# A recurrent attention and expert block on eight cores: another static order of all engines, and the convolution taps kept with the constants

## What was changed

The 12 tap columns of each unit move out of the two projection buffers into the tile of constants, which is loaded once; a projection transfer no longer waits for the convolutions of two units before. The lists of steps of SyncE, TensorE, VectorE, ScalarE and GpSimd are replaced by others with the same steps. In SyncE's new list each weight transfer stands where its buffer comes free. TensorE's old list has the group of experts 0 in unit 0 and group 3 in unit 3; the new one has group 0 in unit 3 and group 3 in unit 6. In its middle TensorE begins a unit's projections of z and k up to two units ahead.

Of the diff, the taps, the starts of SyncE's list, the start, a stretch and the end of TensorE's list, and one stretch of ScalarE's list:

```diff
-WPC = 8 * P + 3 * TAPS
+WPC = 8 * P
...
-NCONST = P + 4 + 2 * HEADS + 1
+TAP_AT = P + 4 + 2 * HEADS + 1
+NCONST = TAP_AT + HEADS * 3 * TAPS
...
         def tap_of(u, n, j):
-            at = 8 * P + n * TAPS + j
-            return wpc[:, u % 2, at:at + 1]
+            at = TAP_AT + (u * 3 + n) * TAPS + j
+            return consts[:, at:at + 1]
...
                 for step in ("project_z", "project_k1", "project_v1", "project_q"):
                     after(sp, step, u - 2)
-                if h == 1:
-                    for step in ("conv_k3", "conv_v3", "conv_q3"):
-                        after(sp, step, u - 2)
-                cols = slice(0, 4 * P) if h == 0 else slice(4 * P, WPC)
+                cols = slice(h * 4 * P, (h + 1) * 4 * P)
                 sp.dma_start(wpc[:, u % 2, cols], wproj[u * P:(u + 1) * P, cols]).then_inc(d_wp[u % 2], 16)
...
-            load_projections(0, 1); load_prologue(); load_gate_up(0, 1); load_projections(0, 0); load_down(0)
-            load_down(1); load_projections(1, 0); load_gate_up(1, 1); load_projections(1, 1); load_down(2)
-            load_gate_up(0, 0); load_gate_up(2, 1); load_projections(2, 1); route_out(); load_projections(2, 0)
...
+            load_projections(0, 1); load_prologue(); load_projections(0, 0); load_out(0); load_projections(1, 0)
+            load_projections(2, 0); load_projections(1, 1); load_projections(2, 1); load_gate_up(0, 1)
+            load_projections(3, 0); load_out(1); load_projections(3, 1); load_gate_up(0, 0); load_projections(4, 1)
+            load_projections(4, 0); load_gate_up(1, 0); load_out(2); load_gate_up(1, 1); route_out()
+            load_projections(5, 1); load_projections(5, 0); load_gate_up(2, 0); load_out(3); load_down(0)
...
-            project_z(0, fresh=True); project_q(0); project_v(0, 0, ("plus_z", 0)); project_v(0, 1)
-            project_k(0, 0, ("gate_plus", 0)); project_k(0, 1); beta_mm(); route_turn()
-            expert_gate_up(0, 0, ("conv_k3", 0)); expert_gate_up(0, 1); norms(0); level(0, 0)
-            project_q(1, ("expert_hidden", 0), fresh=True); turn_v(0, ("conv_v3", 0)); shared_down(); level(0, 1)
-            inv_w(0, 1); level(0, 2); project_z(1, ("copy_v", 0)); level(0, 3); inv_t(0, 1)
-            project_v(1, 0, ("plus_z", 1)); project_v(1, 1); inv_w(0, 2); level(0, 4); inv_t(0, 2)
...
-            inv_w(15, 5); inv_t(15, 5); inv_x(15); turn_k(15, ("expert_hidden", 15)); inv_w(15, 6); expert_down(14)
-            inv_t(15, 6); solve(15, 0); turn_o(14); grow(15, 0); old(15, 1); solve(15, 1); expert_down(15)
-            grow(15, 1); out_project(14); old(15, 2); solve(15, 2); grow(15, 2); old(15, 3); solve(15, 3)
-            read_out(15); turn_o(15); out_project(15)
...
+            project_z(0, fresh=True); project_k(0, 0); project_k(0, 1); project_v(0, 0, ("plus_z", 0))
+            project_v(0, 1); beta_mm(); project_q(0, ("conv_k3", 0)); norms(0); route_turn(); level(0, 0)
+            project_z(1, ("conv_v3", 0), fresh=True); level(0, 1); shared_down(); inv_w(0, 1); level(0, 2)
+            project_k(1, 0, ("gate_plus", 0)); inv_t(0, 1); project_k(1, 1); inv_w(0, 2); turn_v(0, ("plus_z", 1))
+            inv_t(0, 2); level(0, 3); project_z(2, ("copy_v", 0), fresh=True); inv_w(0, 3)
+            project_q(1, ("conv_k3", 1)); inv_t(0, 3); level(0, 4); project_v(1, 0, ("plus_z", 2)); inv_w(0, 4)
...
+            solve(5, 2); inv_w(6, 3); grow(5, 2); level(6, 5); inv_t(6, 3); old(5, 3)
+            project_k(8, 0, ("gate_plus", 7)); solve(5, 3); project_k(8, 1); read_out(5); inv_w(6, 4); level(7, 0)
+            inv_t(6, 4); project_v(7, 0, ("plus_z", 8)); level(6, 6); inv_w(6, 5); project_v(7, 1); inv_t(6, 5)
+            inv_x(6); turn_o(5); turn_k(6, ("conv_k3", 8)); inv_w(6, 6); norms(7)
+            expert_gate_up(3, 0, ("copy_k", 6)); expert_gate_up(3, 1); level(7, 1); inv_t(6, 6); out_project(5)
...
+            solve(15, 0); expert_down(13); grow(15, 0); turn_o(14); old(15, 1); solve(15, 1)
+            expert_gate_up(14, 0, ("copy_k", 15)); grow(15, 1); expert_gate_up(14, 1); old(15, 2); solve(15, 2)
+            expert_gate_up(15, 0, ("expert_hidden", 14)); grow(15, 2); old(15, 3); expert_gate_up(15, 1)
+            solve(15, 3); read_out(15); out_project(14); expert_down(14); expert_down(15); turn_o(15)
+            out_project(15)
...
-            square(10); copy_x(9); quads(9, 1); copy_o(8); copy_w(9, 6); tap_q(11); log_n(10); half_n(10)
-            copy_u(9, 0); copy_v(10); copy_w(10, 1); gate_plus(11); plus_z(11); copy_u(9, 1); copy_w(10, 2)
-            exp_e(11); tail_e(11); copy_u(9, 2); gate_exp(10); copy_w(10, 3); tap_v(11); tap_k(11); copy_w(10, 4)
-            copy_u(9, 3); quads(10, 0); out_square(9); quads(10, 1); out_log(9); copy_w(10, 5); out_rms(9)
-            copy_k(10); silu_v(11); silu_kq(11); copy_x(10); square(11); expert_silu(10); copy_o(9); copy_w(10, 6)
-            log_n(11); half_n(11); tap_q(12); copy_u(10, 0); plus_z(12); gate_plus(12); copy_w(11, 1); exp_e(12)
...
+            copy_o(9); copy_x(10); log_n(11); half_n(11); copy_w(10, 6); expert_silu(7); copy_w(11, 1)
+            copy_u(10, 0); copy_k(10); silu_v(11); tap_q(12); copy_w(11, 2); copy_v(11); silu_kq(12); copy_u(10, 1)
+            gate_plus(12); copy_w(11, 3); square(12); copy_u(10, 2); plus_z(13); exp_e(13); tail_e(13); tap_k(13)
+            copy_u(10, 3); tap_v(12); out_square(10); copy_w(11, 4); gate_exp(12); out_log(10); out_rms(10)
+            copy_w(11, 5); copy_o(10); copy_x(11); quads(11, 0); log_n(12); half_n(12); quads(11, 1); copy_w(11, 6)
```

More of the change, by code:

```diff
@@ L725, in _ @@
[L725 to L734, removed]
@@ L1494, in route_copy @@
                 A(route_t, CHB[0:EXPERTS, P:P + TAIL], ACT.Copy).then_inc(sig("route_copy", 0), 1)
-            route_exp(); plus_z(0); tap_q(0); gate_plus(0); tap_v(0); exp_e(0); tap_k(0); tail_e(0); beta_sig()
-            silu_kq(0); square(0); shared_silu(); expert_silu(0); silu_v(0); route_copy(); log_n(0); gate_exp(0)
-            half_n(0); tap_q(1); shared_sig(); copy_v(0); copy_w(0, 1); plus_z(1); tap_v(1); gate_plus(1)
-            copy_w(0, 2); exp_e(1); tail_e(1); gate_exp(1); tap_k(1); copy_w(0, 3); silu_v(1); copy_w(0, 4)
@@ L1500, in _ @@
-            silu_kq(1); quads(0, 1); quads(0, 0); copy_w(0, 5); copy_k(0); square(1); copy_x(0); log_n(1); half_n(1)
-            tap_q(2); copy_w(0, 6); plus_z(2); copy_w(1, 1); copy_u(0, 0); gate_plus(2); copy_v(1); exp_e(2)
-            tap_v(2); copy_u(0, 1); copy_w(1, 2); tail_e(2); copy_u(0, 2); copy_w(1, 3); gate_exp(2); tap_k(2)
-            copy_w(1, 4); copy_u(0, 3); quads(1, 1); quads(1, 0); copy_w(1, 5); out_square(0); copy_k(1); out_log(0)
-            out_rms(0); silu_kq(2); copy_x(1); expert_silu(1); copy_o(0); square(2); copy_w(1, 6); silu_v(2)
@@ L1505, in _ @@
-            log_n(2); half_n(2); copy_u(1, 0); tap_q(3); plus_z(3); copy_w(2, 1); copy_v(2); copy_u(1, 1); tap_v(3)
-            gate_plus(3); copy_w(2, 2); exp_e(3); copy_u(1, 2); copy_w(2, 3); tail_e(3); tap_k(3); copy_w(2, 4)
-            quads(2, 0); copy_u(1, 3); quads(2, 1); copy_w(2, 5); out_square(1); copy_k(2); out_log(1); copy_x(2)
-            out_rms(1); silu_kq(3); square(3); expert_silu(2); copy_w(2, 6); copy_o(1); silu_v(3); log_n(3)
-            half_n(3); copy_u(2, 0); plus_z(4); tap_q(4); copy_w(3, 1); copy_v(3); gate_plus(4); copy_u(2, 1)
@@ L1510, in _ @@
-            tap_v(4); copy_w(3, 2); exp_e(4); copy_u(2, 2); tail_e(4); gate_exp(3); copy_w(3, 3); tap_k(4)
-            copy_w(3, 4); copy_u(2, 3); quads(3, 0); quads(3, 1); out_square(2); copy_w(3, 5); out_log(2); copy_k(3)
-            out_rms(2); silu_kq(4); copy_x(3); square(4); expert_silu(3); copy_o(2); copy_w(3, 6); silu_v(4)
-            log_n(4); half_n(4); copy_u(3, 0); plus_z(5); copy_w(4, 1); copy_v(4); copy_u(3, 1); tap_q(5); tap_v(5)
-            copy_w(4, 2); gate_plus(5); gate_exp(4); exp_e(5); tail_e(5); copy_u(3, 2); copy_w(4, 3); tap_k(5)
@@ L1515, in _ @@
-            copy_w(4, 4); quads(4, 1); copy_u(3, 3); copy_w(4, 5); quads(4, 0); out_square(3); copy_k(4); out_log(3)
-            out_rms(3); silu_kq(5); copy_x(4); square(5); expert_silu(4); copy_w(4, 6); silu_v(5); copy_o(3)
-            log_n(5); half_n(5); tap_q(6); copy_u(4, 0); plus_z(6); copy_w(5, 1); gate_plus(6); copy_v(5)
-            copy_u(4, 1); tap_v(6); copy_w(5, 2); exp_e(6); copy_u(4, 2); copy_w(5, 3); gate_exp(5); tap_k(6)
-            copy_w(5, 4); copy_u(4, 3); quads(5, 1); quads(5, 0); tail_e(6); copy_w(5, 5); out_square(4); copy_k(5)
@@ L1520, in _ @@
-            out_log(4); copy_x(5); out_rms(4); silu_kq(6); expert_silu(5); copy_o(4); square(6); copy_w(5, 6)
-            silu_v(6); log_n(6); half_n(6); copy_u(5, 0); tap_q(7); plus_z(7); copy_w(6, 1); copy_v(6); gate_plus(7)
-            copy_u(5, 1); tap_v(7); copy_w(6, 2); exp_e(7); tail_e(7); copy_u(5, 2); copy_w(6, 3); gate_exp(6)
```

(101 more changed lines are left out.)

623 lines of the change are left out of this document (311 added, 312 removed).

## The computation

```python
xn = layernorm(x)
q, k, v = [silu(causal_conv4(xn @ W, taps)) for W in (Wq, Wk, Wv)]   # 4 taps per channel
g = -exp(A_log) * softplus(xn @ Wfa @ Wfb + dt_bias)
beta = sigmoid(xn @ Wb)
q, k = l2norm(q) * D ** -0.5, l2norm(k)
for t in range(T):                       # per batch row and head
    S = S * exp(g[t])[:, None]
    S = S + outer(k[t], (v[t] - k[t] @ S) * beta[t])
    o[t] = q[t] @ S
s = (rmsnorm(o, o_norm_w) * sigmoid(xn @ Wga @ Wgb)) @ Wo
routed = sum over the 8 best experts: weight * (silu(xn @ gate) * (xn @ up)) @ down
out = x + s * silu(routed + sigmoid(xn @ sh_gate1) * shared_expert(xn))
```

## Baseline

| | us |
|---|---|
| median of 3 runs (lowest, highest) | 491.8 (490.2, 498.67) |
| the profiled execution's own time | 493.05 |
| its span on the slowest core (core 4) | 491.3 |
| spans of the 8 cores | 479.3 to 491.3 |
| TensorE busy with matmuls | 423.9 |
| VectorE busy | 324.9 |
| ScalarE busy | 308.5 |
| GpSimd busy | 139.9 |
| moved by DMA | 28.35 MB, 58 GB/s in the mean |

### Its profile

How to read it: one execution, slowest core, us unless ns; L and a number is a source line. 1 busy time by engine, 2 the same in 40 slices (tenths; PEclk the granted TensorE clock), 3 DMA queues, 4 the chain that set the end, 5 groups by cost and what they waited for, 6 DMA issues and landing times.

```text
span 491.3 us, 23790 instructions; the slowest of 8 cores (479.3 to 491.3 us)
## 1 busy us (share of the span) xinstructions
PE 423.9 (86%) x9877; PEld 310.1 (63%) x9877; DVE 324.9 (66%) x1081; ACT 308.5 (63%) x682; POOL 139.9 (28%) x267
## 2 busy tenths in 40 slices
PE   3877799799989999898989988999889898989873
PEld 1554476557676766657666757666666776668651
DVE  3275758756877677776877768677757687484622
ACT  3395665738676566749595748667666877573422
POOL 2023322422423141333323414323324142133200
PEclk8798969979999799979999999989989899597955
DMA  7415300426020320301201612013032120000000
GB/s 203 145 29 85 102 12 5 92 69 175 9 89 9 116 79 24 101 19 51 81 3 31 188 28 78 5 45 101 3 100 79 35 80 14 3 3 3 3 2 11
DMA packets 19836, 28.35 MB, mean 58 GB/s; under 512 B 1936, under 2 KB 9360, under 8 KB 19728
## 3 DMA queue, kind: packets, MB, share of 16 engines
q1 hardware_dynamic: 19728, 26.82, 19.7%
HBM read 26.64 MB, written 0.16 MB: 55 GB/s over the span
## 4 chain that ended last, share of the span: by engine, by line
PE 56%; ACT 19%; issue 12%; DVE 10%; DMA 1%; POOL 0%; ACTq 0%; DVEq 0%
PE FB L468 7%; ACT L1287 6%; PE LV L525 6%; PE FB L460 5%; PE CHB L619 4%; PE IA L553 4%; PE IA L575 4%; PE CHB L607 3%; PE FB L651 3%; PE CHB L626 3%; PE ACC L659 3%; PE FB L453 2%; ACT Tf L1395 2%; PE LV L511 2%; DVE KpQ L927 1%
## 5 line engine op out<-in xcount | busy, mean ns | idle before, releaser
L1598 POOL TENSOR_TENSOR kq<-kq,tot 128x256 f32<-128x256 f32 x96 | 63.9, 666 | 170.3 <-PE LV L525 128.6
L1287 ACT ACT_TABLE_LOAD x74 | 94.9, 1283 | 2.0 <-PEq L1733 0.7
L927 DVE TENSOR_TENSOR KpQ<-KpQ,tot 128x320 f32<-128x320 f32 (+1 forms) x96 | 58.6, 611 | 3.2 <-PE LV L525 2.9
L525 PE MATMUL LV<-KpQ,kq 128*32 128x16 f32 (+1 forms) x2560 | 40.6, 193 | 10.7 <-issue 5.2
L1418 ACT ACTIVATE U<-CHB,scal 128x128 f32<-128x128 f32 x64 | 23.3, 365 | 41.0 <-PE CHB L619 40.5
L525 PEld LDWEIGHTS LV<-KpQ,kq 128*32 128x32 f32 x2560 | 31.3, 117 | 24.4 <-issue 15.7
L860 DVE SCALAR_TENSOR_TENSOR act_v<-FB,wpc,act_v 128x511 f32<-128x511 f32 (+2 forms) x48 | 35.3, 736 | 5.8 <-ACT act_v L1331 5.4
L553 PEld LDWEIGHTS IA<-T,Bs 32*32 32x32 f32 x2048 | 24.4, 112 | 23.1 <-issue 16.0
L468 PE MATMUL FB<-xT,wpc 128*128 128x512 f32 x64 | 38.0, 699 | 1.0 <-ACT lz L1295 1.0
L1378 ACT ACTIVATE Ws<-IA 128x64 f32<-128x64 f32 x64 | 14.3, 223 | 38.4 <-PE IA L553 38.0
L651 PE MATMUL FB<-xT,gu 128*128 128x128 f32 x256 | 35.4, 289 | 2.9 <-DVE kq L852 2.3
(11 more groups left out here) (174 smaller groups left out, 919.9 us busy)
## 6 DMA issues: line engine op xcount, KB each, us to landing
gu<-wgu SPq DMA_DIRECT2D x32, 256.0 KB, 4.3
wpc<-wproj SPq DMA_DIRECT2D x16, 262.0 KB, 4.2
wpc<-wproj SPq DMA_DIRECT2D x16, 256.0 KB, 3.5
dw<-wdown SPq DMA_DIRECT2D x16, 256.0 KB, 3.0
wbc<-route_rows SPq DMA_DIRECT2D x16, 128.0 KB, 5.2
wo<-wout SPq DMA_DIRECT2D x16, 128.0 KB, 3.9
xw<-x SPq DMA_DIRECT2D x1, 512.0 KB, 5.9
pro<-wab SPq DMA_DIRECT2D x1, 256.0 KB, 6.2
```

What stands on the lines that cost most here:

```text
L525: m = mm(packed(small_lv(u)[block_of(b), at:at + n * HT], n, s), k[:, c, b, :], seconds(q[:, c:c + n, b, :], s), start=True, stop=True)
L927: tt(q, q, by.to_broadcast([P, (EXT - lo) // (2 * s), s]), ALU.mult).then_inc(sig(f"queries{l}", u), 1)
L1287: ac.preload_act_table_set(name)
L1598: tt(k, k, by.to_broadcast([P, hi // (2 * s), s]), ALU.mult).then_inc(sig(f"keys{l}", u), 1)
```

## A guess before measuring

TensorE was taken to bound the kernel, leaving only its idle time, 68 us, to win. From 491.8 us, 9 us for table loads and 3 us at the end were subtracted, giving 480 us, range 468 to 496.

## Timing with the edit

The kernel now needs 4.6% less time.

The kernel after takes 468.9 us (median of 4, 467.39 to 469.89) where the kernel before took 495.2 us in the same session (median of 4, 490.2 to 504.19). In some executions of any of these kernels the cores of one die show a lower granted clock and the time is longer, so the ratios compare the others only: here 468.4 us, the mean of three, with 491.0 us, the mean of two, a ratio of 0.9539, 95% interval 0.9484 to 0.9595, so 4.6% faster.

What follows compares the result with a forecast made beforehand.

Steps and rivals of the forecast that it cites:

- 9 us for table loads: ScalarE, all units: 52 table loads for 74 take 28 us off ScalarE and, at the chain's share, 9 us off the span.
- 3 us for the end: Last 37 us: experts 14 and 15 between the last unit's solves, 4.4 us of work filling gaps, win 3 us.
- The bound: TensorE, whole kernel: another order can win only its idle time, 11.75 us at start, 42.9 middle, 13.5 end, 68 in all.
- a lower clock as a danger of a busier TensorE: TensorE: being busier may get it a lower granted clock; the middle had 0.92, the end 0.70; no time given.
- The start was to bring nothing: First 36 us: fewer weights are fetched, but expert 0 no longer fills the first unit's gaps; nothing won.
- The taps' place: Separate place for the taps frees the weights' buffer earlier; worth nothing by itself, as DMA has 1% of the chain.
- The strongest way to the other side: Projections and level 0, two units ahead, wait 0.75 us more per unit at TensorE's queue head: 504 us; slower by over 2% 0.20.

## Looking back

### Why the prediction was right in its direction and range, and wrong in its reason

The measured time, 468.9 us, lies at the low edge of the range of 468 to 496 us; the forecast was 480 us, from 9 us for table loads and 3 us for the end. That it came out on the right side was luck, as the larger of the two terms was hardly there and the feature that the gain hangs on was counted as a danger. The main cause of the 4.6% is that the new order starts each unit's level chain early: level 0 stands far ahead of level 1 (13.3 us of measured time for 4.2 us), and the VectorE and GpSimd steps between the two, which read level 0, have long ended when TensorE comes to level 1 (GpSimd's by 5.8 us for 2.0 us). With level 0 and its readers alone put back beside the norms, the kernel took 494.3 us, 1.0047 of before (2.9 us from level 0 to level 1, a little less than before, and a granted clock of 0.894 for 0.909); with it half-way, 0.9805, half of the gain; with only the readers late, 0.979. The early start is necessary for the gain. Whether it would be enough in the old order wasn't tried. How the gain comes about is shown in part: 15.7 us of the mean span are less idle time and 11.9 us are a higher granted clock, and what undoing the early start takes away again is mostly clock, 13.3 of 16.3 us with only the readers late and 11.7 of 17.8 us half-way.

- **The bound was said to be TensorE's idle time, 68 us, as all that an order can win.** Half right. Idle time fell by 15.7 us in the mean of the cores, most of it in the middle, but 11.9 us more came out of the busy time, as the granted clock rose from 0.90 to 0.93 or 0.94 on both dies. The prediction named a lower clock as a danger of a busier TensorE; the opposite took place, and its own rows pointed there: the middle of the kernel before was 90% busy at 0.92, the end 23.53 of 37 us, or 64%, at 0.70. The Trainium skill, "TensorE: Matmul & The Clock Gate", section "The HAM clock gate", says that the clock is gated by how busy the engine has lately been; the direction from before to after agrees (idle 62.6 to 46.9 us in the mean of the cores, clock 0.90 to 0.94). The run with only the readers late doesn't follow so simply: it idles less than before (49.9 for 62.6 us) and still spends more of the middle at the lower level (59 for 45 us).
- **Fewer table loads were to win 9 us: 52 for 74.** This is the step that failed. The count was wrong, 66 in the trace, and so was the price. Eight loads are 8 x 1.283 = 10.3 us of ScalarE, and taking nearly all loads away, 85.6 us of ScalarE, made the old order only 1.7% faster (0.9827, interval 0.9637 to 1.0016) and the new one 0.5%. At 8 us for 66 loads, eight are worth about 1 us, an estimate, where the prediction had 9. The loads' share of the chain was read as time that could be won. A chain goes through whatever ended last at each point, and when that goes another step ends a little earlier in its place. The difference between those two gains, about 1.2 points or 6 us, is an upper guess at what hiding loads brought, and its intervals are wide. On the price of one switch, the Trainium skill, "ScalarE: Activation LUTs", section "What ACT_TABLE_LOAD costs", gives 1283 ns for the load and about 1380 ns more for a drain. The trace agrees on the load (1283 ns) and shows no such drain: 66 instructions and 85.6 us went from ScalarE, 1.3 us each, and in the chain of waits of the kernel before the next activation starts 10 to 20 ns after a load.
- **Experts as filler at the end were to win 3 us.** The end did become better by 5 us of idle time on the slowest core, and its clock was 0.92 for 0.70. But putting off the experts by three units in the old order, alone, changed nothing (1.0008), so filler isn't the reason by itself.
- **The start was to bring nothing.** It cost 2.2 us more of idle time on the slowest core.
- **The taps' place was worth nothing by itself.** Right, from both sides: the transfers' part alone measured 0.9983, and putting the taps back into the new kernel 0.9526 against 0.9539. SyncE waits long in its list, but the list of TensorE's waits names no weight transfer.
- **The strongest way to the other side was the early start of level 0 and of the projections, as steps that block the head of a queue.** The prediction looked at the right feature with the wrong sign. Here the early steps didn't block, as what they need was earlier still: the k projection stands 22.4 us ahead of level 0 where it stood 10.6 us.

Open: why moving three VectorE steps and one of GpSimd costs so much clock for so little idle time; how much of that loss is lateness, and how much that the three steps then stand in one group; and how the gain splits between the early k projection and the early level 0, as level 0 was moved and the projection was not.

### What to carry to other kernels

In a kernel whose engines all run static lists, measure for each consumer how long the last of its producers has ended when it starts, and compare orders by that; the shares of a chain of waits tell who was last, not what is won when he is faster. Start the head of a long chain across engines one unit earlier than looks needed: here about 2 us between GpSimd's reader of level 0 and level 1 won nothing, 3 us won half, and 6 us won 4.6%. The distance on TensorE alone would have misled, as 13.9 us of it with late readers won only half. Count the steps in a list that the price hangs on, rather than reading a pattern off a stretch of it.

### What the runs showed of the hardware

TensorE's idle time alone doesn't tell the clock that it is granted. Between the two kernels TensorE lost 15.7 us of idle time and with it 37 us at the lower clock level over the whole run (96 to 59 us), which made the same 9877 matmuls 11.9 us shorter. The kernel with only the readers of level 0 late idled 3.0 us more than the kernel after, and the same matmuls took 13.3 us longer at a granted clock of 0.90 for 0.94; against the kernel before it idled 12.7 us less and was granted the same 0.90. What in the orders makes the difference stays open. So two orders whose idle time differs by 3 us differ by 16 us, over 3%, here, and the granted clock of all cores has to be read beside the idle time.
